# Third group's rows spread by TensorE, roles of fewer field quads given to accumulating DMAs, one accumulator in the last tile

**Trace summary.** How to read it: one execution, slowest core, us unless ns; L and a number is a source line. 1 busy time by engine, 2 the same in 40 slices (tenths; PEclk the granted TensorE clock), 3 DMA queues, 4 the chain that set the end, 5 groups by cost and what they waited for, 6 DMA issues and landing times.

```text
span 180.1 us, 3296 instructions; the slowest of 8 cores (174.0 to 180.1 us)
## 1 busy us (share of the span) xinstructions
PE 163.4 (91%) x959; PEld 122.0 (68%) x959; DVE 133.3 (74%) x431; ACT 105.1 (58%) x360; POOL 100.8 (56%) x110
## 2 busy tenths in 40 slices
PE   6949997997959999389999999999999999999895
PEld 3329435685747877267888568878887868766793
DVE  1149687888949383199985999999596999788602
ACT  2130789979722679435575759637867956970101
POOL 2780588976978245488973641372339755681000
PEclk9996999999996999969999999999999999999999
DMA  5789995866274888927869996875785449500000
GB/s 124 200 235 218 268 270 135 142 103 114 51 127 69 141 152 178 221 43 154 145 114 188 155 223 144 163 148 93 158 175 116 100 87 248 132 0 5 0 4 0
DMA packets 17477, 24.06 MB, mean 134 GB/s; under 512 B 3315, under 2 KB 9780, under 8 KB 17460
## 3 DMA queue, kind: packets, MB, share of 16 engines
q0 software_dynamic: 6928, 11.01, 36.7%
q1 hardware_dynamic: 10532, 12.84, 26.4%
HBM read 12.31 MB, written 0.00 MB: 68 GB/s over the span
## 4 chain that ended last, share of the span: by engine, by line
PE 40%; DMA 21%; POOL 20%; issue 10%; DVE 7%; ACT 0%; POOLq 0%; DVEq 0%
DMA acc_p<-tmp 18%; POOL raw L467 13%; PE yq L949 8%; PE l0bank L908 7%; PE yq L951 7%; PE yq L950 7%; POOL acc_p L494 5%; PE l0bank L956 5%; DVE acc_d L749 4%; DVE h_lo L713 2%; DMA raw<-tables_dram,idx 1%; PE gx L987 1%; DMA ids_sb<-ids_dram 1%; PE small L989 1%; POOL bd_hi L484 1%
## 5 line engine op out<-in xcount | busy, mean ns | idle before, releaser
L580 ACT ACTIVATE tmp<-yq,xs 128x128 f32<-128x128 f32 x228 | 64.3, 397 | 25.4 <-PE yq L951 19.1
L494 POOL DMA_DIRECT2D acc_p<-tmp x41 | 37.3, 909 | 44.0 <-DMA acc_p<-tmp 24.7
L949 PE MATMUL yq<-w_hi,h_hi 128*128 128x512 f32 x117 | 56.3, 482 | 0.2
L749 DVE SCALAR_TENSOR_TENSOR acc_d<-yq,xs,acc_d 128x128 f32<-128x128 f32 x180 | 49.6, 340 | 3.1 <-PE yq L951 1.8
L908 PE MATMUL l0bank<-z,w 128*128 128x256 f32 (+1 forms) x170 | 42.2, 363 | 8.8 <-DVE z L390 5.8
L950 PE MATMUL yq<-w_lo,h_hi 128*128 128x512 f32 x117 | 46.6, 398 | 0.0
L951 PE MATMUL yq<-w_hi,h_lo 128*128 128x512 f32 x117 | 46.5, 398 | 0.0
L467 POOL DMA_INDIRECT raw<-tables_dram,idx x32 | 37.5, 1172 | 13.4 <-issue 7.5
L908 PEld LDWEIGHTS l0bank<-z,w 128*128 128x128 f32 x170 | 30.3, 208 | 17.9 <-issue 7.9
L949 PEld LDWEIGHTS yq<-w_hi,h_hi 128*128 128x128 f32 x117 | 22.3, 190 | 6.7 <-DVE acc_d L749 1.4
L951 PEld LDWEIGHTS yq<-w_hi,h_lo 128*128 128x128 f32 x117 | 22.4, 191 | 5.2
(11 more groups left out here) (120 smaller groups left out, 159.5 us busy)
## 6 DMA issues: line engine op xcount, KB each, us to landing
acc_p<-tmp POOLq DMA_DIRECT2D x41, 256.0 KB
w_sb<-w_dram SPq DMA_DIRECT2D x8, 512.0 KB, 7.7
w_sb<-w_dram SPq DMA_DIRECT2D x16, 256.0 KB
gbuf<-w0b_dram SPq DMA_DIRECT2D x3, 320.0 KB, 5.2
w<-w0a_dram SPq DMA_DIRECT2D x2, 384.0 KB, 3.8
w<-wt_dram SPq DMA_DIRECT2D x3, 256.0 KB
raw<-tables_dram,idx POOLq DMA_INDIRECT x32
z<-wt_dram SPq DMA_DIRECT2D x2, 256.0 KB
```

The costliest lines, as they stand in the source:

```text
L494: nc.gpsimd.dma_start(acc_p[:, t % 2, chain, :], tmp[:, TMP_INDEX[k] % TMPS, :], accum_op=ALU.add).then_inc(pool_add[chain], 16)
L580: ins = nc.scalar.activation(out[:, m * N:(m + 1) * N], yq[:, k % YBANKS, m * N:(m + 1) * N], ACT.Copy, scale=xs[:, t, i:i + 1])
L749: ins = nc.vector.scalar_tensor_tensor(out=acc[:, cols], in0=yq[:, k % YBANKS, cols], scalar=xs[:, t, i:i + 1], in1=acc[:, cols], op0=ALU. ...
L949: nc.tensor.matmul(bank, h0_hi[:, g % 2, lhs], w1_hi[:, rhs], start=True, stop=False)
```

**Starting point.**

| engine | busy us | share of the span |
|---|---|---|
| PE (TensorE matmul) | 163.4 | 91% |
| DVE (VectorE) | 133.3 | 74% |
| ACT (ScalarE) | 105.1 | 58% |
| POOL (GpSimd) | 100.8 | 56% |

**Reference program.**

```python
e = stack of 64 looked up rows                       # [512, 64, 16]
h = e
for W in (W0, W1, W2):                               # W0 64x64x128, W1 and W2 64x128x128
    h = einsum('bid,bjd,ijn->bnd', e, h, W.reshape(64, h.shape[1], 128))
    outs.append(h)
z = sum(concatenate(outs, axis=1), axis=-1)          # [512, 384]
h = relu(concatenate([z, dense_ctx], axis=1) @ W_top1 + b_top1)
h = relu(h @ W_top2 + b_top2)
y = h @ W_top3
```

**Change tried.** Group 2's rows are no longer spread by ten DMAs of SyncE (bring_base(2)) but by four matmuls with selection matrices at slot 11 and two ScalarE copies, as group 1's are; the selection matrices get a tensor of their own, and group 2's transposes and products begin at slot 15, not 16 and 17. In tile 0 the quads 11 and 14 go from P to V and D, in tile 1 the quads 4 and 11 from P to D and V. The last tile has no P: six letters change, F and Q quads add to one accumulator, and one fold of acc_p is left. ScalarE copies x out before the W1 half of the same slot. Two tower matmuls leave slots 126 and 127 for the time after the last quad, and the four dense ones go behind the last g_product.

```diff
 ROLES = [
-    "DDFPPDPVPDPPDPPP",
-    "FPDPPPDPPDPPDPVD",
+    "DDFPPDPVPDPVDPDP",
+    "FPDPDPDPPDPVDPVD",
     "FDPDPVPDPDPDPDPD",
...
-    "FPDPDQQDQQQDDDDD",
+    "FQDQDQVDQQVDDDDD",
 ]
-BASE1_AT = 2
+BASE_AT = [None, 2, 11]
-HEAD = [None, 4, 1, 5, 0]
+HEAD = [None, 4, -1, 5, 0]
-XT_AT = [None, 3, 0, 5, 0]
+XT_AT = [None, 3, -1, 5, 0]
-LIN1_SLOT = {SLOTS - 2: 1, SLOTS - 1: 2}
-CHAIN = {k: 1 if k // QUADS >= TILES - 2 else sum(...) % 2 for k in POOL_QUADS}
+CHAIN = {k: 1 if k // QUADS == TILES - 2 else sum(...) % 2 for k in POOL_QUADS}
+        select = sb("select", [P, 2, P])
-        xa_out, xb_out = gx[:, 0:P], small[:, 0:P]
+        xa_out, xb_out = gx[:, 0:WIDE], small[:, 512 - WIDE:]
-        select_a, select_b = tmp[:, TMPS - 1, 0:P], tmp[:, TMPS - 1, P:2 * P]
+        select_a, select_b = select[:, 0, :], select[:, 1, :]
 # SyncE
-            bring_base(2)
 # ScalarE
+            def rows_out(g, done):
+                cols = slice(0, WIDTH[g])
+                act.wait_ge(selected, 4 * g + 3)
+                copy(xa[:, g % 2, cols], xa_out[:, cols], done)
+                act.wait_ge(selected, 4 * g + 4)
+                copy(xb[:, g % 2, cols], xb_out[:, cols], done)
...
+                for g in range(1, NG):
+                    if s == XT_SLOT[g] + 1:
+                        x_out(g)
                 for c in HIGH_ORDER:
                     if HIGH_AT[c] == s:
                         w1_high(c)
...
-                for g in range(1, NG):
-                    if s == XT_SLOT[g] + 1:
-                        x_out(g)
+                if s == BASE_AT[1]:
+                    rows_out(1, base1_act)
+                if s == BASE_AT[2]:
+                    act.wait_ge(z_ready, DVE_Z[1])
+                    rows_out(2, base2_act)
 # VectorE, last tile
-                    dve.wait_ge(acc_half, 2 * (ACC_INDEX[NARROW - 3] + 1))
-                    dve.wait_ge(act_quad, ACT_INDEX[SECOND[t]] + 1)
-                    dve.wait_ge(pool_add[1], 16 * adds_by(TILES, 1))
-                    nc.vector.tensor_tensor(acc, acc, acc_p[:, t % 2, 1, :], ALU.add).then_inc(fold, 1)
+                    dve.wait_ge(acc_half, 2 * accs_through(NARROW - 2))
+                    dve.wait_ge(pool_sum, len(SUM_QUADS))
+                    nc.vector.tensor_tensor(acc, acc, acc_p[:, t % 2, 0, :], ALU.add).then_inc(fold, 2)
                 elif step == 1:
-
-                    dve.wait_ge(acc_half, 2 * (ACC_INDEX[NARROW - 2] + 1))
-                    dve.wait_ge(pool_sum, len(SUM_QUADS))
-                    nc.vector.tensor_tensor(acc, acc, acc_p[:, t % 2, 0, :], ALU.add).then_inc(fold, 1)
-                elif step == 2:
                     dve.wait_ge(fold, 4 * t + 2)
...
-                if NARROW - 3 <= s < NARROW:
-                    fold_last(s - NARROW + 3)
+                if NARROW - 2 <= s < NARROW:
+                    fold_last(s - NARROW + 2)
 # TensorE
+                half = WIDTH[g] // 2
                 for h in range(2):
-                    rows, cols = slice(h * F, (h + 1) * F), slice(h * F, (h + 1) * F)
+                    rows, cols = slice(h * F, (h + 1) * F), slice(h * half, (h + 1) * half)
...
-                if s in LIN1_SLOT:
-                    pe.wait_ge(top_in, TOP_LOADED)
-                    lin1_h0(LIN1_SLOT[s])
...
+                lin1_h0(m)
...
             g_product(TILES - 1)
+            for m in all_m:
+                nc.tensor.matmul(lin1_out[m], wt1d_sb[dense_rows[m], :], dense_t[dense_rows[m], :], start=False, stop=False)
```

More of the change, by code:

```diff
@@ L165 @@
 ACT_INDEX = {k: e for e, k in enumerate(ACT_QUADS)}
-SECOND = [t * QUADS + ROLES[t].index("P") for t in range(TILES)]
+SECOND = [t * QUADS + ROLES[t].index("P") if "P" in ROLES[t] else None for t in range(TILES)]
 POOL_QUADS = [k for k in range(SLOTS) if ROLE[k] == "P" and k not in SECOND]
-CHAIN = {k: 1 if k // QUADS >= TILES - 2 else sum(m // QUADS == k // QUADS and m < k for m in POOL_QUADS) % 2 for k in POOL_QUADS}
+CHAIN = {k: 1 if k // QUADS == TILES - 2 else sum(m // QUADS == k // QUADS and m < k for m in POOL_QUADS) % 2 for k in POOL_QUADS}
 CHAIN_INDEX = {k: sum(m < k and CHAIN[m] == CHAIN[k] for m in POOL_QUADS) for k in POOL_QUADS}
@@ L186, with accs_through @@
 TOP_SLOT, TOP_STEP = 101, 3
+def accs_through(slot):
+    return sum((v_slot(k) if ROLE[k] == "V" else k) <= slot for k in ACC_INDEX)
 def accs_by(t):
@@ L280, in tower @@
         base1_act = sem("base1_act")
+        base2_act = sem("base2_act")
         base_dve = sem("base_dve")
-        base_in = [None, None] + [sem(f"base_in{g}") for g in range(2, NG)]
+        base_in = [None] * 3 + [sem(f"base_in{g}") for g in range(3, NG)]
         turned = sem("turned")
@@ L398, in wait_base @@
                 engine.wait_ge(base1_act, 2)
+            elif g == 2:
+                engine.wait_ge(base2_act, 2)
             else:
@@ L732, in accumulate @@
                     return
-                if NARROW - 2 <= k < NARROW:
-                    dve.wait_ge(fold, 4 * t + 3 - (NARROW - k))
+                if k == NARROW - 1:
+                    dve.wait_ge(fold, 4 * t + 2)
                 if k == FIRST_D[t]:
@@ L788, in fold_last @@
                 if step == 0:
-                    dve.wait_ge(acc_half, 2 * (ACC_INDEX[NARROW - 3] + 1))
-                    dve.wait_ge(act_quad, ACT_INDEX[SECOND[t]] + 1)
-                    dve.wait_ge(pool_add[1], 16 * adds_by(TILES, 1))
-                    nc.vector.tensor_tensor(acc, acc, acc_p[:, t % 2, 1, :], ALU.add).then_inc(fold, 1)
+                    dve.wait_ge(acc_half, 2 * accs_through(NARROW - 2))
+                    dve.wait_ge(pool_sum, len(SUM_QUADS))
+                    nc.vector.tensor_tensor(acc, acc, acc_p[:, t % 2, 0, :], ALU.add).then_inc(fold, 2)
                 elif step == 1:
-                    dve.wait_ge(acc_half, 2 * (ACC_INDEX[NARROW - 2] + 1))
-                    dve.wait_ge(pool_sum, len(SUM_QUADS))
-                    nc.vector.tensor_tensor(acc, acc, acc_p[:, t % 2, 0, :], ALU.add).then_inc(fold, 1)
-                elif step == 2:
                     dve.wait_ge(fold, 4 * t + 2)
-                    dve.wait_ge(acc_half, 2 * (ACC_INDEX[NARROW - 1] + 1))
+                    dve.wait_ge(acc_half, 2 * accs_through(NARROW - 1))
                     nc.vector.tensor_tensor(acc[:, 0:2 * N], acc[:, 0:2 * N], acc[:, 2 * N:4 * N], ALU.add).then_inc(fold, 1)
@@ L845, in _ @@
                         low(g)
-            fold_last(3)
+            fold_last(2)
             dve.wait_ge(fold, 4 * TILES)
@@ L892, in turn_x @@
                     pe.wait_ge(base1_act, 2)
-                elif g > 1:
+                elif g == 2:
+                    pe.wait_ge(base2_act, 2)
+                else:
                     pe.wait_ge(base_in[g], 16 * 10)
@@ L1016, in _ @@
                 for g in range(1, NG):
-                    if g == 1 and s == BASE1_AT:
+                    if g < len(BASE_AT) and s == BASE_AT[g]:
                         select_rows(g)
@@ L1036, in _ @@
             all_m = range(H1 // P)
+            pe.wait_ge(top_in, TOP_LOADED)
             for m in all_m:
[L1038 to L1041, removed]
+                lin1_h0(m)
             pe.wait_ge(ones_ready, 1)
```

**Outcome.** The edit saved 3.0% of the run time.

| | before | after |
|---|---|---|
| median us (runs) | 181.27 (180.86 to 182.64, 4) | 176.11 (175.5 to 176.4, 4) |
| span, slowest core | 180.1 | 174.3 |
| span, other cores | 174.0 to 178.5 | 171.3 to 172.6 |
| busy us PE / DVE / ACT / POOL, slowest core | 163.4 / 133.3 / 105.1 / 100.8 | 162.0 / 137.5 / 103.3 / 96.3 |

The ratio is 0.9698, with a 95% interval of 0.9639 to 0.9757: faster by 5.2 us.

A forecast was written before the change was run, and what follows sets the result against it. The prediction took TensorE to set the pace from layer 1 to the last quad, all but full except in three holes on the slowest core. Its terms, 0.3 + 4.5 + 0.4 - 0.7 = 4.5 us, gave 177.0 us, range 173.8 to 180.8.

The forecast's parts named there:

- the hole of TensorE at 77 us: Slowest core: TensorE waits 3.58 us for VectorE's products, queued behind a fold that had waited 6.16 us for an accumulating DMA.
- The rival reading: From the roles-alone run, not the prediction: group 2's row DMAs slow the accumulating ones; hole stays, 179.5 to 182 us.
- fold holes: TensorE's holes at 54 and 77 us, 5.5 us in all, of which half to two thirds would go.
- low clock behind them: Granted clock of 0.83 over 50 to 60 us and 0.89 over 70 to 80 us, 2.8 us in all.
- the chains end about a DMA earlier: Tiles 0 and 1: one DMA fewer in each of four accumulating chains; with the clock, 4.5 us gained.
- the hole of 1.96 us at 54 us: Slowest core: TensorE waits for VectorE's products behind a fold; the low clock after it is worth about 1.7 us.
- The clock behind the hole: After the hole at 77 us: granted clock 0.89 over 70 to 80 us, worth about 1.1 us.
- Group 2's rows: Hole at 42 us: 1.2 us gained by removing row DMAs against some 0.9 us of new TensorE work; 0.3 us net.
- VectorE's extra work: Tiles 0 and 1: four more quads or adds on VectorE free banks later, a loss of 0.7 us.
- The last tile: One fold of 0.69 us less ahead of the final VectorE work that ends the tile: 0.4 us gained.
- the forecast's list of three: TensorE's holes on the slowest core: 1.23 us at 42 us, 1.96 us at 54 us, 3.58 us at 77 us.
- The sum: Whole kernel: 0.3 + 4.5 + 0.4 - 0.7 = 4.5 us gained, to 177.0 us.

**Why the prediction was right, and where its terms were off.**

**The main cause: accumulating DMAs of tiles 0 and 1 no longer hold up the fold of tile 1.** The forecast said that the hole of TensorE at 77 us came from VectorE standing in a fold (the addition of the DMAs' accumulator to its own) that waited for an accumulating DMA, and that two DMAs less in each of the two tiles would shorten it. That mechanism held. With the role strings of tiles 0 and 1 changed alone, the kernel took 174.17 us against 181.61 us beside it (ratio 0.9596, 0.9515 to 0.9676), the wait of 4.4 to 6.5 us ahead of the fold was gone on all eight cores, and the stretch from tile 0's sum matmul to tile 1's took 14.6 us instead of 20.5 us. The rival reading, that the DMAs which spread group 2's rows were in the way, fell: with those alone removed, the fold still waited 6.39 us on the slowest core and the kernel took 180.76 us against the same 181.61 us.

**The term was under-sized.** I took half to two thirds of the fold holes and of the low clock behind them, 4.5 us in all. The stretch lost 5.9 us by the median. The failing step was "the chains end about a DMA earlier": it supposed that the wait shrinks by one DMA, and all of it went. A late DMA delays the next: before, on the slowest core, GpSimd waited 10.5 us between 28 and 80 us for earlier accumulating DMAs ahead of the next ones, and ScalarE in turn waited 3.0 us for tmp buffers that such DMAs still read. After, GpSimd's accumulating DMAs waited 9.5 us for ScalarE in that time and none for a DMA on the slowest core (0 to 3.8 us on the eight cores, 1.9 to 10.5 before): the backlog no longer forms. With tile 1's roles alone changed the stretch was 16.3 to 18.7 us on the four cores that can be compared, and with all roles kept and W2's loads moved away from these DMAs it was 17.8 to 19.3 us. It needed tile 0's too to reach 14.6 us.

**One of the two holes was no fold waiting for a DMA.** The forecast counted the hole of 1.96 us at 54 us, with 1.7 us of low clock, as the second of its fold holes. The profile puts that fold's wait down to ScalarE, whose last scaled quad of tile 0 it needs:

```profile
52.69 0.69 DVE L774 TENSOR_TENSOR acc_d<-acc_d,acc_p 128x512 f32<-128x512 f32 x1 [2.65 <-ACT tmp L580]
```

On the seven other cores this fold waited 0.4 to 1.3 us, for a DMA, and TensorE's hole behind it was 0.8 us or none. The forecast had read the slowest core alone, and the 5.9 us come from the fold of tile 1.

**The clock behind the hole was rightly counted.** Before, the granted clock was 0.83 to 0.89 over 70 to 80 us on all eight cores: it was at 2.4 GHz up to TensorE's hole of 1.3 to 3.9 us and fell to 1.2 GHz within 1 us of the hole's end; after the change it is 1.00 there on all eight. The Trainium skill, "TensorE: Matmul & The Clock Gate", section "What's actually happening", says that the throttled clock is the default and activity releases it; the rows agree, as the clock fell behind a hole of TensorE and not elsewhere in this stretch. The new hole of 2.3 us (at 44 to 48 us) left the clock at 1.00 on five of eight cores, so a hole of this length does not always cost it.

**Group 2's rows, forecast as +0.3 us, turned into a loss of 1.2 us.** The forecast set the 1.2 us wait for row DMAs against 0.9 us of TensorE work. It priced the work and missed the in-order queue of ScalarE: in the changed kernel, ScalarE's copies of the spread rows stand ahead of the copy of the high half of group 1's h0, ScalarE waited 2.2 us for the selection matmuls, VectorE waited 2.7 us for that high half, and TensorE 2.3 us for the first product of group 2. With the high half copied first, the first stage (from h_whole, ScalarE's copy that ends layer 0 of the first group, to tile 0's sum) took 44.3 us and not 45.5, the kernel 174.56 us. With the row DMAs put back in the changed kernel the stage took 44.3 us too and the kernel 174.60 us, beside 175.61 us for the changed kernel. In the kernel before the same spread gained 0.3 us: the waits of ScalarE and VectorE were there too, but TensorE waited only 0.5 to 0.9 us for the products. That VectorE had less to do there is the likely reason; it wasn't tested.

**VectorE's extra work, forecast at 0.7 us, was right in size:** the role strings alone lengthened the first stage from 43.6 to 44.4 us. The forecast had it as PSUM banks freed later; what grew was TensorE's wait for VectorE's products, from 0.8 to 1.4 us in the mean of the eight cores between 20 and 63 us, and only one core shows a wait of TensorE for VectorE's accumulation (1.4 us).

**The last tile, forecast at 0.4 us, gave nothing.** Changed alone it measured 181.49 us against 181.61 us (ratio 1.0031, 0.9981 to 1.0081). The forecast counted the fold of 0.69 us that goes and not the two additions that come: the stretch in which tile 6's h_lo (the low part of its layer 1 output) comes behind one of them lengthened by 0.9 us on every core, and the next won back 0.4 us. In the changed kernel that h_lo started 0.7 us later, behind the new addition, and took 1.36 us beside GpSimd's additions, against 0.73 to 0.76 us before; no run takes one of the two away.

**A part that the forecast left out.** Copying x ahead of the W1 half cut TensorE's wait for x from 1.27 to 0.32 us on the slowest core, a hole at 28 us that the forecast's list of three lacks, but the first stage became only 0.1 to 0.2 us shorter by it (44.41 us with the roles alone, 44.26 us with this order and the last tile added): a wait for a product, 0.72 us, came behind it.

**The sum came close partly by luck.** By the medians the fold's stretch gave 1.4 us more than forecast and the rows 1.5 us less, which cancel; the last tile's 0.4 us did not come, and 0.4 us before layer 1 and 0.7 us behind the last tile came without being forecast. The slowest core's time fell by 5.2 us, forecast 4.5.

**What stays open.** From the last tile's sum to the output's DMA, 4 of 8 cores took 10.4 to 10.5 us before, the others 8.84; after, and with the high half first, all took 8.94. The longer time goes with TensorE's clock, and its size agrees: the four long cores had a granted clock of 0.83 over 164 to 174 us, which is 1.7 us lost, and the four short ones 1.00; with the role strings alone it is 0.83 (160 to 170 us) on the four cores that took 10.5 us and 1.00 on the others. What makes it fall is open: with the last tile's change alone 2 of 8 cores were long, with the rows alone 2 of 8, with all but the rows 1 of 8. It is worth up to 1.6 us on a slowest core; whether the last tile's change or the moment at which a core arrives there decides it wasn't settled.

**What to carry to other kernels.**

When an in-order engine waits for the end of a chain of dependent DMAs, look at who releases each issue of the chain: if it is the previous DMA, the chain has a backlog, and taking a few links out can remove the whole wait, not one link's worth. Price a transfer that is moved to compute engines by the place of its copies in each in-order queue and by what stands behind them, not by its busy time. Split a change of several parts by milestones that every core has, and run the parts alone: here one of four parts carried the gain, one was a loss inside the whole though a small gain alone, and the loss was a matter of one line's position.

**What the runs showed of the hardware that I had not expected.**

- The slowest core sets the time, and waits for DMAs spread the cores: spans of 174.0 to 180.1 us before, 171.3 to 174.3 after. What spread is left after stands in the start, up to h_whole: 17.9 to 21.2 us, the longest on the slowest core. The stretch with the fold took 19.4 to 21.5 us on eight cores before and 14.62 to 14.63 after.
- Instructions of VectorE took longer beside GpSimd's, in the cases looked at. A subtraction of 128x128 (h_lo), with a median of 0.40 us, took 1.36 us while GpSimd added 128x512 tiles. For tile 2 it took 1.99 us beside GpSimd's two products of 128x256, and 0.28 us on core 0 of the changed kernel without the rows, where these products start after it. In the last tile of the kernel before a fold of 128x512 took 1.77 us beside GpSimd's additions, and the next one, after they had ended, 0.69 us.
- Accumulating DMAs of a 128x512 tile landed after 3.4 to 4.6 us between 20 and 70 us of the kernel after, and after up to 5.2 us later (slowest core). In the kernel before, one that was issued at 65.53 us held up the fold until 71.35 us, with W2's loads running.
